# A four-block transformer kernel on one core: splitting into parts ahead of the normalising, and one GpSimd subtraction for four

## The chip, the cores and the metric

The kernel runs on one core of one Trainium2 chip. The metric is the device time of one execution in microseconds (us). A core has TensorE (PE, with its weight loads listed as PEld), VectorE (DVE), ScalarE (ACT), GpSimd (POOL) and SyncE (SP), which here issues the DMAs. Each engine works through its own instructions in program order and waits for others by semaphores.

## The reference, cut to what matters

Four blocks follow each other on x of 8 x 1024 tokens by 256 columns, each of them of the form `x = x + layernorm(block(layernorm(x)))`: softmax attention with low-rank ("latent") projections, a ternary MLP, attention with a quadratic feature map, and a ternary projection. What the change touches are the projections in front of the two attentions.

```python
c_q = x @ W_dq                    # 256 -> 64
Q = (c_q @ W_uq)                  # 64 -> 16 heads x 16
c_kv = x @ W_dkv
K = (c_kv @ W_uk)
V = (c_kv @ W_uv)
...
q = (hidden_states @ Wq.T).reshape(b, t, HEADS, FEAT)
k = (hidden_states @ Wk.T).reshape(b, t, HEADS, FEAT)
v = (hidden_states @ Wv.T).reshape(b, t, HEADS, HD)
mu = x.mean(axis=-1, keepdims=True)      # over the 16 features of a head
var = ((x - mu) ** 2).mean(axis=-1, keepdims=True)
xn = (x - mu) / jnp.sqrt(var + LN_EPS) * gamma + beta      # for q and for k
```

The attentions' matmuls on q and k work in bf16, but with the precision of fp32: each value is stored as the sum of three bf16 parts, high, middle and low.

## The kernel before, in words

The work is a row of passes, one behind the other: weights, latent, attention with softmax, mix, MLP, features, attention without softmax, mix, ternary. x stays in SBUF. The latent pass (`latent_pass`, L470) and the features pass (`features_pass`, L1476) go over 64 tiles of 128 tokens in 16 groups of four tiles; u is the parity of the group and picks one of two buffers, n = 2i + u is the group's number.

A group in the latent pass: VectorE takes the statistics (L153, L157), ScalarE the root (L163), VectorE the inverse (L168) and the normalised rows xn (L174, four instructions of 128x256). TensorE turns them (L182); ScalarE copies them to xt (L573); TensorE projects down (L625); ScalarE copies (L580); TensorE projects up to the heads in four PSUM banks (L634) and to the values (L642). Then comes the split of each of the four chunks of 512 columns: the high part is a cast by ScalarE (L587), VectorE subtracts it from PSUM into rest (L539) and casts rest to the middle part (L542), and GpSimd subtracts that from rest and writes the low part (L555). SP stores values (L500) and parts (L668) to DRAM. VectorE's order is written out by `staggered`: norm of group n+2, then split of group n. ScalarE writes a group's high parts only after the store of the group two before it in the same buffer has landed.

A group in the features pass has the same start (L153 to L182, L1598). TensorE then projects queries, keys and values together (L1654 for each of the four tiles t, 8 matmuls of 512 columns per pair of tiles; L1661 for values). For each tile ScalarE squares the result (L1607) and copies it (L1608), VectorE sums the squares of each head (L1545), the first pair of tiles in `sum_squares(.., 0)`, the second in `sum_squares(.., 1)`. ScalarE takes the root of the variances (L1622), VectorE the reciprocal (L1551) and multiplies it on (L1556, four products of 128x512, in `scale_heads`). TensorE turns the result (L1671, two banks for four chunks), ScalarE scales it by gamma and beta into feat (L1630). Then the split, here with both parts on VectorE and over all 2048 columns at once: cast of feat to the high part (L1563), subtraction into rest (L1566; one buffer), cast to the middle part (L1568); GpSimd subtracts for the low part (L1580).

Each engine's order in the features pass is written out by `lagged`: a list of stages with a lag in rounds, where a round is two groups. A step is one group n of the newest stage:

- VectorE: measure(n), sum_squares(n-2, 0), norm(n), sum_squares(n-2, 1), split(n-4), scale_heads(n-2).
- ScalarE: take_features(n-4), first pair of heads (n-2), root(n), second pair of heads (n-2), root_of_heads(n-2), take_turned(n).
- TensorE: turn_features(n-4), project(n-2), turn(n).

The groups on GpSimd follow in their order, each behind one wait for the middle part.

Of the kernel before, what the change touches and what calls it, by code (L numbers as in the profile page):

```python
# [31 lines left out]
ALU = mybir.AluOpType  # L32
# [111 lines left out]
def wait_alone(eng, sem, value, alone):  # L144

    eng.wait_ge(sem, value)
    eng.sem_inc(alone, 1)  # L147
# [53 lines left out]
def lagged(eng, groups, *stages):  # L201


    rounds, most = groups // 2, max(lag for lag, _ in stages)

    def round_of(i, exists):
        for u in range(2):
            for lag, fn in stages:
                if exists(lag):
                    fn(i - lag, u)  # L210

    for i in range(most):
        round_of(i, lambda lag: lag <= i)
    with eng.Fori(most, rounds) as i:
        round_of(i, lambda lag: True)
    for i in range(rounds, rounds + most):
        round_of(i, lambda lag: i - lag < rounds)
# [23 lines left out]
def of_group(z, x, n):  # L241

    return [x[:, bass.ds(n * z.G + t, 1), :] for t in range(z.G)]
# [226 lines left out]
def latent_pass(nc, z, m, first):  # L470
    G, DC, GROUPS = z.G, z.DC, z.TILES // z.G
    with ExitStack() as ctx:
        def sb(name, shape, dt=F32):
            return [ctx.enter_context(nc.sbuf_tensor(f"l_{name}{u}", shape, dt)) for u in range(2)]
# [3 lines left out]
        parts, rest = sb("parts", [P, PARTS, 4, z.GT], BF16), sb("rest", [P, 4, z.GT])  # L478
# [12 lines left out]
        @block.sync  # L491
        def _(sp):
            for u in range(2):
                sp.sem_inc(stored[u], STORED)

            def store(i, u):
                n = 2 * i + u
                sp.wait_ge(vx_ready, 2 * n + 3)
                for t in range(G):
                    sp.dma_start(m.v_dram[bass.ts(i, z.UPB), :, u * G + t, :].rearrange("g p k -> p g k"),  # L500
                                 vx[u][:, t, :, :].rearrange("p (g h) k -> p g (h k)", g=z.UPB)).then_inc(stored[u], 16)
                sp.wait_ge(low_done, n + 3)
                store_parts(sp, z, m, parts[u], stored[u], i, u)

            for n in range(4):
                store(n // 2, n % 2)
            for u in range(2):
                sp.wait_ge(stored[u], STORED * 2)
            sp.wait_ge(first_set, 4)
            for dst, src in unit_operands(z, m, *first, 0):  # L510
                sp.dma_start(dst, src).then_inc(first_loaded, 16)
            with sp.Fori(2, GROUPS // 2) as i:
                for u in range(2):
                    store(i, u)
            sp.wait_ge(first_loaded, 16 * 15)
            for u in range(2):
                sp.wait_ge(stored[u], STORED * (GROUPS // 2 + 1))
# [28 lines left out]
        @block.gpsimd  # L546
        def _(pool):
            set_rows(z, pool, first[0], first[1], True, first_set, 0)
            pool.sem_inc(low_done, 2)
            with pool.Fori(0, GROUPS // 2) as i:  # L550
                for u in range(2):
                    n = 2 * i + u
                    for j in range(4):
                        wait_alone(pool, mid_done, 4 * n + j + 1, m.alone)
                        last = pool.tensor_tensor(parts[u][:, 2, j, :], rest[u][:, j, :], parts[u][:, 1, j, :],  # L555
                                                  ALU.subtract)
                    last.then_inc(low_done, 1)

        @block.scalar
        def _(act):  # L560
# [110 lines left out]
def set_rows(z, eng, q, k, softmax, step, done):  # L671

    low, high = slice(32, MAIN), slice(STACK, P)
    some, wide = slice(z.HPU // 2, z.HPU), slice(0, z.HPU if softmax else z.HPU // 2)
    for tile, rows, heads, fill in ((q, low, some, 0.0), (q, high, wide, 0.0), (k, low, some, 0.0), (k, high, wide, 1.0)):
        eng.memset(tile[rows, heads, :], fill).then_inc(step, 1)
        done += 1
        eng.wait_ge(step, done)
# [797 lines left out]
def features_pass(nc, z, m):  # L1476
    G, DC, GROUPS, H2 = z.G, z.DC, z.TILES // z.G, 2 * z.H
    W = 2 * z.D
    with ExitStack() as ctx:
        def sb(name, shape, dt=F32):  # L1480
            return [ctx.enter_context(nc.sbuf_tensor(f"g_{name}{u}", shape, dt)) for u in range(2)]
# [6 lines left out]
        parts = sb("parts", [P, PARTS, 4, z.GT], BF16)  # L1488
        rest = ctx.enter_context(nc.sbuf_tensor("g_rest", [P, 4, z.GT], F32))
# [12 lines left out]
        @block.sync  # L1502
        def _(sp):
            for u in range(2):
                sp.sem_inc(v_stored[u], V_STORED)
                sp.sem_inc(stored[u], STORED)

            def store_values(i, u):
                sp.wait_ge(vx_ready, 2 * (2 * i + u) + 3)
                for t in range(G):  # L1510
                    sp.dma_start(m.v_dram[bass.ts(i, z.UPB), :, u * G + t, :].rearrange("g p k -> p g k"),
                                 vx[u][:, t, :, :].rearrange("p (g h) k -> p g (h k)", g=z.UPB)).then_inc(v_stored[u], 16)

            def store_features(i, u):
                sp.wait_ge(low_done, 2 * i + u + 2)
                store_parts(sp, z, m, parts[u], stored[u], i, u)

            staggered(sp, GROUPS, store_values, store_features)
            for u in range(2):
                sp.wait_ge(v_stored[u], V_STORED * (GROUPS // 2 + 1))  # L1520
                sp.wait_ge(stored[u], STORED * (GROUPS // 2 + 1))

        @block.vector
        def _(dve):
            for u in range(2):
                last = dve.memset(vx[u][:, :, :, 16:32], 1.0)
            last.then_inc(ones_ready, 1)
            dve.sem_inc(var_ready, 2)
            dve.sem_inc(rest_done, 2)

            def measure(i, u):
                n = 2 * i + u
                statistics(m, dve, of_group(z, m.x, n), raw[u], mv[u], raw_done, mv_ready, n)

            def norm(i, u):
                n = 2 * i + u
                inverse(dve, sd[u], rs[u], sd_ready, rs_ready, n)
                dve.wait_ge(turned, n + 1)
                normalise(dve, xn[u], of_group(z, m.x, n), mv[u], rs[u]).then_inc(xn_ready, 1)

            def sum_squares(i, u, pair):
                n = 2 * i + u
                for t in (2 * pair, 2 * pair + 1):
                    dve.wait_ge(sq_ready, G * n + t + 1)
                    dve.tensor_reduce(var[u][:, t, :], sq[t % 2][:, :].rearrange("p (h f) -> p h f", f=z.DK), AX.X,  # L1545
                                      ALU.add).then_inc(var_ready, 1)

            def scale_heads(i, u):
                n = 2 * i + u
                dve.wait_ge(hsd_ready, n + 1)  # L1550
                dve.reciprocal(hrs[u][:, :, :], hsd[u][:, :, :]).then_inc(hrs_ready, 1)  # L1551
                dve.wait_ge(hrs_ready, n + 1)
                for t in range(G):
                    view = qk[u][:, t, :].rearrange("p (n d h) -> p n d h", d=z.DK, h=z.HPU)
                    inverses = hrs[u][:, t, :].rearrange("p (n h) -> p n h", h=z.HPU).unsqueeze(2)
                    last = dve.tensor_tensor(view, view, inverses.to_broadcast([P, H2 // z.HPU, z.DK, z.HPU]), ALU.mult)  # L1556
                last.then_inc(qn_ready, 1)

            def split(i, u):
                n = 2 * i + u  # L1560
                dve.wait_ge(feat_ready, 4 * n + 6)
                dve.wait_ge(stored[u], STORED * i + STORED)
                dve.tensor_copy(parts[u][:, 0, :, :], feat[u][:, :, :]).then_inc(high_done, 1)  # L1563
                dve.wait_ge(high_done, n + 1)
                dve.wait_ge(low_done, n + 1)
                dve.tensor_tensor(rest[:, :, :], feat[u][:, :, :], parts[u][:, 0, :, :], ALU.subtract).then_inc(rest_done, 1)  # L1566
                dve.wait_ge(rest_done, n + 3)
                dve.tensor_copy(parts[u][:, 1, :, :], rest[:, :, :]).then_inc(mid_done, 1)  # L1568

            lagged(dve, GROUPS, (0, measure), (1, lambda i, u: sum_squares(i, u, 0)), (0, norm),  # L1570
                   (1, lambda i, u: sum_squares(i, u, 1)), (2, split), (1, scale_heads))

        @block.gpsimd
        def _(pool):
# [259 lines left out]
```

## Time and profile before

| what | value |
|---|---|
| median of 3 runs | 2960.91 us (2954.92 to 2962.0) |
| the profiled execution's own time | 2961.86 us |
| its span in the profile | 2959.7 us |
| PE busy | 2508.8 us, 85% |
| DVE busy | 2276.6 us, 77% |
| ACT busy | 1784.9 us, 60% |
| POOL busy | 577.6 us, 20% |
| mean granted TensorE clock | 0.938 of full speed |

Rows of a timeline read: start in us from the span's start, duration in us, engine, line of the kernel, operation, output <- input, shape, count of instructions merged in the row, and in brackets the idle time ahead of it with what ended it. For merged rows the duration runs from the start of the first to the end of the last; successive instructions of one engine overlap by about 0.08 us. A duration holds the time in which an instruction was issued but could not go on.

### The profile page before, as it was taken

The page shows a single profiled execution, that of the slowest core. Times are in us where ns is not written, and L with a number is a line of the kernel's source. Part 1 is how long each engine was busy: PE and PEld are TensorE (multiplying, and loading weights), DVE is VectorE, ACT ScalarE, POOL GpSimd, SP SyncE. Part 2 cuts the span into 40 slices and gives each one's busy share as a digit, 9 for nine tenths or more (in the row PEclk, how much of TensorE's full clock was granted, in tenths as well). Part 3 has the DMA queues.
Part 4 walks back from the last instruction along what each step waited for, and adds up shares of the span by engine and source line. Part 5 has one row for each costly group of instructions (what it writes and reads, how often), then busy time and mean ns, then how long its engine had stood idle before and what let it go on. Part 6 is the DMA issues. An engine that isn't in the chain of part 4 may idle for free. (4 is left out here: it accounts for less than half of the span.)

```text
span 2959.7 us, 60061 instructions
## 1 busy us (share of the span) xinstructions
PE 2508.8 (85%) x15239; PEld 1160.4 (39%) x15239; DVE 2276.6 (77%) x5893; ACT 1784.9 (60%) x2938; POOL 577.6 (20%) x650
## 2 busy tenths in 40 slices
PE   2687999999999999577999978884899999995656
PEld 1342333333333333254666655553222222222545
DVE  5887888888888888286777767997667666665968
ACT  0452666666666666315777747664677777773446
POOL 0445111111121111230000001222222222222300
PEclk9897999999999999888999999997899999997879
DMA  5495232332323322240000003445644444442403
GB/s 169 155 286 187 83 92 89 91 93 86 107 80 100 94 86 79 85 168 1 0 0 0 0 1 100 156 146 167 161 142 141 137 136 139 140 127 99 142 15 113
DMA packets 243316, 309.97 MB, mean 105 GB/s; under 512 B 39472, under 2 KB 177408, under 8 KB 243200
## 3 DMA queue, kind: packets, MB, share of 16 engines
q1 hardware_dynamic: 242752, 307.50, 33.6%
q10 hardware_dynamic: 448, 1.31, 0.2%
q14 instruction: 91, 0.75, 0.1%
q8 instruction: 25, 0.41, 0.1%
HBM read 181.29 MB, written 126.88 MB: 104 GB/s over the span
## 5 line engine op out<-in xcount | busy, mean ns | idle before, releaser
L893 ACT ACTIVATE a_p<-psum 128x1024 f32<-128x1024 f32 (+3 forms) x768 | 588.1, 813 | 303.0 <-PE psum L996 298.4
L893 ACT ACTIVATE b_p<-psum 128x512 f32<-128x512 f32 (+5 forms) x768 | 453.5, 654 | 164.4 <-PE psum L996 163.5
L948 DVE CUSTOM_DVE_ANT_0 a_dump<-psum,a_bias 128x128 bf16<-128x128 f32 (+3 forms) x1024 | 445.6, 487 | 105.7 <-PE psum L985 74.4
L996 PE MATMUL psum<-b_qs,b_ks 96*128 96x512 bf16 (+7 forms) x1536 | 320.9, 330 | 36.0 <-DMA b_vs<-values 35.7
L946 DVE TENSOR_REDUCE a_peak<-psum 128x1 f32<-128x512 f32 x512 | 326.1, 685 | 21.7 <-PE psum L985 20.2
L1010 PE MATMUL psum<-b_p,b_vs 128*32 128x512 f32 (+3 forms) x3072 | 328.5, 499 | 8.0 <-POOL b_p L866 8.0
L925 DVE COPY b_twin<-psum 128x512 f32<-128x512 f32 (+3 forms) x384 | 213.5, 556 | 146.6 <-PE psum L996 144.9
L985 PE MATMUL psum<-a_ks,a_qs 112*128 112x128 bf16 (+2 forms) x1008 | 294.0, 336 | 37.9 <-DVE a_peak L948 19.9
L866 POOL TENSOR_SCALAR_AFFINE_SELECT a_p<-a_p 128x512 f32<-128x512 f32 x256 | 162.4, 635 | 767.2 <-ACT a_p L893 767.2
L866 POOL TENSOR_SCALAR_AFFINE_SELECT b_p<-b_p 128x512 f32<-128x512 f32 x256 | 162.4, 634 | 455.2 <-DVE b_p L928 440.2
L996 PE MATMUL psum<-a_qs,a_ks 114*128 114x512 bf16 x1008 | 248.0, 328 | 3.4 <-ACT a_p L893 1.8
L928 DVE SCALAR_TENSOR_TENSOR b_p<-psum,b_twin 128x512 f32<-128x512 f32 (+3 forms) x384 | 214.5, 558 | 40.0
L996 PEld LDWEIGHTS psum<-b_qs,b_ks 96*128 96x128 bf16 (+1 forms) x1536 | 110.1, 98 | 339.9 <-issue 173.7
L1444 PE MATMUL psum<-f_xt,w_fc 128*128 128x512 f32 x512 | 223.9, 595 | 4.7 <-ACT f_hid L1385 2.8
L1010 PE MATMUL psum<-a_p,a_vs 128*32 128x512 f32 x2016 | 218.8, 507 | 0.6 <-POOL a_p L866 0.4
L1246 PE MATMUL psum<-wo,m_att 128*128 128x256 f32 x512 | 142.3, 441 | 77.0 <-POOL m_att L1193 74.1
L1580 POOL TENSOR_TENSOR g_parts<-g_rest,g_parts 128x2048 bf16<-128x2048 f32 x16 | 65.2, 4074 | 667.1 <-DVE g_parts L1568 667.1
L985 PEld LDWEIGHTS psum<-a_ks,a_qs 112*128 112x128 bf16 x1008 | 87.2, 97 | 260.3 <-DVE a_peak L948 124.4
L985 PE MATMUL psum<-first_k,first_q 112*128 112x128 bf16 (+3 forms) x528 | 159.3, 348 | 30.1 <-DMA first_v<-values 16.6
L1455 PE MATMUL psum<-w_proj,f_parts 128*128 128x256 bf16 x1536 | 170.3, 273 | 1.4 <-DVE f_scaled L1333 1.4
L1455 PEld LDWEIGHTS psum<-w_proj,f_parts 128*128 128x128 bf16 x1536 | 150.2, 98 | 19.4 <-DVE f_scaled L1333 1.7
L1246 PEld LDWEIGHTS psum<-wo,m_att 128*128 128x128 f32 x512 | 112.8, 226 | 102.8 <-issue 52.4
(202 smaller groups left out, 3752.8 us busy)
## 6 DMA issues: line engine op xcount, KB each, us to landing
qk_parts<-l_parts SPq DMA_DIRECT2D x96, 256.0 KB
qk_parts<-g_parts SPq DMA_DIRECT2D x96, 256.0 KB, 2.8
b_qs<-qk_parts SPq DMA_DIRECT2D x160, 128.0 KB, 2.9
b_ks<-qk_parts SPq DMA_DIRECT2D x155, 128.0 KB, 2.9
values<-l_vx SPq DMA_DIRECT2D x64, 256.0 KB
sums<-a_osb SPq DMA_DIRECT2D x64, 256.0 KB, 2.4
m_num<-sums SPq DMA_DIRECT2D x64, 256.0 KB
m_inv<-reciprocals SPq DMA_DIRECT2D x64, 256.0 KB
```

What stands on the lines that cost most here:

```text
L866: pool.affine_select(out=diag, in_=diag, compare_op=ALU.is_ge, fill=0.0, base=0, pattern=[[0, HPU], [1, P]], channel_multiplier=-1).then_i ...
L893: act.activation(p[s % SLOTS][:, 2 * k:2 * k + heads, q0(s):512], m.psum[:, at:at + heads, q0(s):512], ACT.Exp if softmax else ACT.Square, ...
L925: dve.tensor_copy(twin[s % 2][:, q0(s):512], bank).then_inc(twin_ready, 1)
L928: dve.scalar_tensor_tensor(out=p[s % SLOTS][:, 3, q0(s):512], in0=bank, scalar=1.0 / z.DK, in1=twin[s % 2][:, q0(s):512], op0=ALU.mult, op ...
L946: last = dve.tensor_reduce(dst, piece, AX.X, ALU.max)
L948: last = dve.tensor_tensor_reduce(dump[c % SRING][:, at:at + w], piece, bias[:, 512 - w:], 1.0, NEG, ALU.add, ALU.max, dst)
L985: last = pe.matmul(m.bank[SB + c % SRING][:, at:at + w], qs[r][0:TOP, hd, qt * P:(qt + 1) * P], ks[r][0:TOP, hd, h * 512:h * 512 + w], sta ...
L996: last = pe.matmul(m.bank[score_bank(s, hd)][:, q0(s):512], ks[r][live, hd, kt * P:(kt + 1) * P], qs[r][live, hd, h * 512 + q0(s):(h + 1) ...
L1010: last = pe.matmul(m.bank[OB[h]][32 * hd:32 * hd + 32, q0(s):512], vs[r][:, kt, 32 * hd:32 * hd + 32], p[s % SLOTS][:, hd, q0(s):512], sta ...
L1246: last = pe.matmul(bank, att[u][:, c, t * P:(t + 1) * P], wo[:, c, :], start=(c == 0), stop=(c == DC - 1))
L1444: last = pe.matmul(m.bank[F0 + j % 4], m.w_fc[:, c, j * P:(j + 1) * P], xt[u][:, c, :], start=(c == 0), stop=(c == DC - 1))
L1455: last = pe.matmul(bank, parts[u][:, part, j, t * P:(t + 1) * P], m.w_proj[:, j, :], start=(part == j == 0), stop=(part == PARTS - 1 and j ...
```

## The change

In the latent pass, the four GpSimd subtractions of a group, each behind its own wait for one cast, become one over all 2048 columns behind the wait for the fourth cast. In the features pass, the order of the stages on VectorE becomes measure(n), sum_squares(n-2, 0), split(n-4), norm(n), sum_squares(n-2, 1), scale_heads(n-2).

```diff
@@ latent_pass, gpsimd
             with pool.Fori(0, GROUPS // 2) as i:
                 for u in range(2):
                     n = 2 * i + u
-                    for j in range(4):
-                        wait_alone(pool, mid_done, 4 * n + j + 1, m.alone)
-                        last = pool.tensor_tensor(parts[u][:, 2, j, :], rest[u][:, j, :], parts[u][:, 1, j, :],
-                                                  ALU.subtract)
-                    last.then_inc(low_done, 1)
+                    wait_alone(pool, mid_done, 4 * n + 4, m.alone)
+                    pool.tensor_tensor(parts[u][:, 2, :, :], rest[u][:, :, :], parts[u][:, 1, :, :], ALU.subtract
+                                       ).then_inc(low_done, 1)
@@ features_pass, vector
-            lagged(dve, GROUPS, (0, measure), (1, lambda i, u: sum_squares(i, u, 0)), (0, norm),
-                   (1, lambda i, u: sum_squares(i, u, 1)), (2, split), (1, scale_heads))
+            lagged(dve, GROUPS, (0, measure), (1, lambda i, u: sum_squares(i, u, 0)), (2, split), (0, norm),
+                   (1, lambda i, u: sum_squares(i, u, 1)), (1, scale_heads))
```

## Rows read from the trace of the kernel before

**Rows 1.** The page, part 1: busy time, share of the span and instructions by engine

```profile
PE 2508.8 (85%) x15239; PEld 1160.4 (39%) x15239; DVE 2276.6 (77%) x5893; ACT 1784.9 (60%) x2938; POOL 577.6 (20%) x650
```

**Rows 2.** Busy time by windows, features: engines, then granted clock, DMA share, GB/s

```profile
1827.76:2015.20 187.44, 159.77 (x620) 103.63 (x619) 184.28 (x277) 127.47 (x198) 44.87 (x11) 0.94 0.48 154
```

**Rows 3.** Timeline, features stage: one step of VectorE, with GpSimd's subtraction

```profile
1895.88 1.40 DVE L153 BATCH_NORM_STATS2 g_raw<-x 128x6 f32 x4
...
1898.88 0.17 DVE L168 RECIPROCAL g_rs<-g_sd 128x4 f32<-128x4 f32 x1
1899.09 1.38 DVE L174 TENSOR_SCALAR g_xn<-x,g_mv,g_rs 128x256 f32 x4
...
1900.38 1.27 DVE L1545 TENSOR_REDUCE g_var<-g_sq 128x32 f32<-128x512 f32 x2
...
1901.57 1.22 DVE L1563 CAST g_parts<-g_feat 128x2048 bf16<-128x2048 f32 x1
...
1905.15 1.23 DVE L1568 CAST g_parts<-g_rest 128x2048 bf16<-128x2048 f32 x1
...
1906.30 0.95 DVE L1551 RECIPROCAL g_hrs<-g_hsd 128x128 f32<-128x128 f32 x1
...
1906.56 4.08 POOL L1580 TENSOR_TENSOR g_parts<-g_rest,g_parts 128x2048 bf16<-128x2048 f32 x1 [12.96 <-DVE g_parts L1568]
...
1907.28 5.72 DVE L1556 TENSOR_TENSOR g_qk<-g_qk,g_hrs 128x512 f32<-128x512 f32 x4
...
1912.92 1.39 DVE L153 BATCH_NORM_STATS2 g_raw<-x 128x6 f32 x4
```

**Rows 4.** Timeline: head products beside an idle GpSimd; normalising beside a subtraction (latent)

```profile
1804.53 2.50 DVE L1556 TENSOR_TENSOR g_qk<-g_qk,g_hrs 128x512 f32<-128x512 f32 x4
...
115.74 1.16 POOL L555 TENSOR_TENSOR l_parts<-l_rest,l_parts 128x512 bf16<-128x512 f32 x1
...
116.18 0.87 DVE L174 TENSOR_SCALAR l_xn<-x,l_mv,l_rs 128x256 f32 x1
```

**Rows 5.** Timeline, features stage: TensorE and ScalarE from one normalising to the squares

```profile
1883.49 1.64 PE L182 MATMUL psum<-ident,g_xn 128*128 128x128 f32 x8 [2.03 <-DVE g_xn L174]
...
1900.52 1.09 PE L182 MATMUL psum<-ident,g_xn 128*128 128x128 f32 x8 [1.82 <-DVE g_xn L174]
...
1901.76 0.41 ACT L1622 ACTIVATE g_hsd<-g_var,eps 128x128 f32<-128x128 f32 x1
...
1905.03 3.60 PE L1654 MATMUL psum<-w_qkv,g_xt 128*128 128x512 f32 x8
...
1908.67 0.60 ACT L1607 ACTIVATE g_sq<-psum 128x512 f32<-128x512 f32 x1
```

**Rows 6.** Features: first full step, all its normalising instructions, the last subtraction

```profile
1810.65 0.69 DVE L1545 TENSOR_REDUCE g_var<-g_sq 128x32 f32<-128x512 f32 x1 [1.03 <-ACT g_sq L1607]
...
L174 DVE TENSOR_SCALAR g_xn<-x,g_mv,g_rs x48: 405/408/414, 1812.8 to 2002.3; 128x256 f32 x48
...
2058.56 4.05 POOL L1580 TENSOR_TENSOR g_parts<-g_rest,g_parts 128x2048 bf16<-128x2048 f32 x1 [4.85 <-DVE g_parts L1568]
```

**Rows 7.** Timeline, latent stage: a split beside an idle GpSimd, and one step

```profile
99.09 0.69 DVE L539 TENSOR_TENSOR l_rest<-psum,l_parts 128x512 f32<-128x512 f32 x1
...
103.35 1.40 DVE L153 BATCH_NORM_STATS2 l_raw<-x 128x6 f32 x4
...
188.68 1.39 DVE L153 BATCH_NORM_STATS2 l_raw<-x 128x6 f32 x4
...
188.94 1.16 POOL L555 TENSOR_TENSOR l_parts<-l_rest,l_parts 128x512 bf16<-128x512 f32 x1 [0.46 <-DVE l_parts L542]
...
191.17 1.38 DVE L174 TENSOR_SCALAR l_xn<-x,l_mv,l_rs 128x256 f32 x4
...
192.47 0.68 DVE L539 TENSOR_TENSOR l_rest<-psum,l_parts 128x512 f32<-128x512 f32 x1
...
198.40 1.39 DVE L153 BATCH_NORM_STATS2 l_raw<-x 128x6 f32 x4
```

## The prediction

> **What bounds the kernel now.** The change touches two stages, so the totals of the page [rows 1] say little: TensorE is busy 85% of the span and VectorE 77%, but in the full steps of the features stage the busy time by windows shows VectorE at 184.3 of 187.4 us and TensorE at 159.8 [rows 2]. VectorE bounds that stage; whatever it waits for, or leaves out, counts there.
>
> Next the timeline of one step (one group of 512 tokens) on VectorE [rows 3]. It begins at 1895.88 and the next at 1912.92: 17.04 us. The reader is to see the four head products (L1556, from 1907.28): 5.72 us, where the same four took 2.50 us while GpSimd was idle [rows 4]. GpSimd's low-part subtraction runs from 1906.56 to 1910.64, and the products finish 2.4 us after it. So the two engines exclude each other here, and the present order pays 3.2 us a step for it.
>
> Does the normalising (L174), which the new order puts behind the split, get past GpSimd? The decisive rows are in the latent stage [rows 4]: one subtraction ran from 115.74 to 116.90, and the first normalising instruction, issued at 116.18, took 0.87 us instead of 0.41 and ended at 117.05, 0.15 us behind GpSimd. It does not get past.
>
> **Features: the new order step by step.** Nothing is added or removed; three instructions of the split move ahead of the inverse and the four normalising ones, and of the second pair of sums of squares. No DMA is issued by the moved code; SP's stores wait for the low parts as before.
> - Up to the sums of the first pair nothing changes: the split then starts 3.00 us into the step (1898.88 less 1895.88, where the inverse stands now) [rows 3]. From its first to its last cast 3.58 us (1901.57 to 1905.15).
> - GpSimd starts 1.41 us after the last cast starts (1906.56 less 1905.15) and runs 4.08. The inverse and the first normalising instruction are ready at about the same moment (the next instruction stands 1.15 us after the cast, the inverse takes another 0.21). Which of the two comes first matters little: behind one normalising instruction GpSimd gets its turn. The remaining ones end 0.15 us plus three spacings of 0.324 ((1.38 - 0.41) / 3) behind GpSimd, so 1.41 + 4.08 + 1.12 = 6.6 after the last cast starts; 6.3 if one was already through. I take 6.5.
> - Then the second sums (1.19 to the next instruction), the wait for the square root on ScalarE, which the split used to hide (0.5: 0.42 for the root and two hand-overs of 0.04), the reciprocal 0.98, the four products unhindered 2.5. VectorE alone comes to 3.00 + 3.58 + 6.5 + 1.19 + 0.5 + 0.98 + 2.42 = 18.2 us, 1.1 more than now: the stall of 3.2 is gone, one of 5.1 (6.5 less the 1.4 us of the normalising) has come, not counting the root.
>
> **What is late next.** Normalised rows feed TensorE, which works in program order: transposes of this group, feature transposes (with ScalarE in between), projection. Now the normalising comes early and this chain has slack. After the change it closes a ring: end of normalising, transposes, features, projection, squares, first sums, split, GpSimd, next normalising. Its pieces [rows 3, 5]:
> - End of normalising (1899.09 + 1.38 = 1900.47) to start of the projection (1905.03): 4.56 us. Here the transposes took 1.09; behind a longer gap on TensorE they took 1.64 (at 1883.49), which I read as the lower of its two clock levels: the granted clock is 0.94 of full over the stage [rows 2], so some stretches are at 1.2 GHz. TensorE will now idle some 5 us before each group, so I take 5.0.
> - Start of the projection to the end of the second square (1908.67 + 0.60): 4.24, and 0.65 for its sum: 4.9.
> - Split 3.58, then 6.5 as above.
> Sum 20.0 us, more than VectorE's 18.2. So each step should last 20.0, and VectorE waits nearly 2 us for squares in it.
>
> **The sum for features.** There are 12 normalisings in full steps (48 instructions); the first starts at 1812.8 and ends 1.38 later, at 1814.2, the last ends at 2002.3 + 0.4 = 2002.7: 11 steps of 17.14 [rows 6]. New: the second sum of that first step ends at 1811.34 (1810.65 + 0.69), plus 3.58 and 6.5 is 1821.4, 7.2 later than now. Eleven steps of 20.0 instead of 17.14 add 31.5. Behind the last normalising the old order still owed a split (4.7: 1901.57 to 1906.30), the new one does not; and in the two steps behind it the second sums (1.19 each) now lie in GpSimd's shadow: 7.1 back. Net **+31.6 us** at the end of the stage (GpSimd's last subtraction, now 2062.6). Bounds: steps of 19.2 (the first normalising ahead of GpSimd, fast transposes, 0.3 saved in hand-overs) give +23, steps of 20.9 give +41.
>
> **Latent: one subtraction instead of four.** 64 subtractions and 64 waits become 16 of each. The casts that now wait for GpSimd come free: the four pairs of subtraction and cast take 5.93 us (192.47 to 198.40) with GpSimd running and took 4.26 without (99.09 to 103.35) [rows 7]. That is 1.67 back per group. But the one subtraction takes 4.08 (the same form in the features stage), begins 0.26 us after the statistics (as the last of the four does now: 188.68, 188.94) and so ends 4.34 into the step; the normalising, ready at 2.49, ends at 4.34 + 1.12 = 5.46, and the next split starts at 5.38 instead of 3.79. New step 5.38 + 4.26 = 9.64, old 9.72: gain and loss cancel, about 1 us gained over the stage. The statistics themselves are not delayed (1.39 with GpSimd running beside). At the end the last low part ends about 1.3 us later (4.08 instead of 1.16, less 1.67 from the casts), and the early groups, whose first cast meets the first subtraction, lose about 1. Together **+1.3 us**, between -3 and +6 (stores of low parts start up to 2.9 us later, in a stage where ScalarE has already waited for them).
>
> The Trainium skill (SBUF — State Buffer, "Who interferes with whom") states the lock that these rows show: GpSimd and a VectorE instruction in a 2-port mode, or with two SBUF inputs, exclude each other for a whole instruction. By that rule, the trace agrees (0.15 us behind GpSimd).
>
> **The sum.** 31.6 + 1.3 = 32.9 us, on an execution of 2961.86 (span 2959.7 and 2.2 around it), which is 0.95 above the median of 2960.91. Taken from the median: **2994 us**, 1.1% slower.
>
> **Rivals.**
> - **The normalising passes GpSimd unhindered**, the one that ends faster. It decides from the point where the four normalising instructions end within 1.4 us of their issue. For it: at 0.41 us for 256 columns they are no faster per column than the statistics, so they might use no second path. Against it: the row with 0.87 us. VectorE's ring would be 5.0 + 4.9 + 3.58 + 2.7 = 16.2 a step; 0.95 x 11 = 10.4 back, +3.4 at the front, 7.1 back at the end: -14, and about -3 in latent: 2944 us. Chance 0.07.
> - The Trainium skill has the rule for this rival (VectorE: DVE Perf Modes, "The TRN2 errata — SBUF-src ops pay a fixed extra latency per instruction"): its cycle formula gives an estimate of 0.33 us at one element per cycle and 0.19 at two, and the trace's 0.41 lies nearer the former, a form that by the SBUF page would not meet GpSimd.
> - **The ring does not bind**: TensorE's chain overlaps VectorE's tail more than I think and the step is VectorE's 18.2. +7.2 + 11.7 - 7.1 + 1.3 = +13: 2974 us. For it: nothing is waited for in this place now. Against it: the pieces are in-order work of three engines. Chance 0.13.
> - **The low clock reaches into the projection**: with 5 us of idle per step, part of the eight 512-column matmuls (3.60 us) runs at half speed, up to 1.7 us a step: 21.5 a step, +17: 3011 us. Chance 0.12.
> - Both edits hidden, or cancelling, within noise: 2961 us. Chance 0.03.
>
> **How the numbers follow.** My forecast holds 0.65; its own range is 2982 to 3008 (features +23 to +41, latent -3 to +6, from 2960.9, without both ends at once). To take in the second and part of the third rival the range is 2973 to 3012. About 0.3% (9 us) is what a measurement of this kernel can tell from no change. Faster by more: 0.08; within: 0.04; slower: 0.88.
>
> **What would show it.** In the changed profile the four normalising instructions should last 5 us instead of 1.4 in both stages, the head products 2.5 instead of 5.7, the second sum of squares should wait for ScalarE's square, the period of the statistics should be 20 us in features and stay near 9.7 in latent, casts in latent should be 0.43 throughout, and TensorE's clock in features should fall below 0.94. I am wrong if the normalising takes 1.4 us, or if the step is near 18.

## The result, and the profile after

The changed kernel takes 2998.39 us (median of 4 runs, 2989.97 to 3014.17) where the kernel before took 2959.07 beside it: ratio 1.014, 95% interval 1.0094 to 1.0186. It is slower, by 1.4%. The profiled execution took 3002.19 us, with a span of 3000.1.

First the place of the loss, by the starts of the passes in the two timelines. Features, from VectorE's first instruction to GpSimd's first of the next pass: 302.6 us before (1767.7 to 2070.3), 338.7 after (1771.0 to 2109.8), 36.1 more. The first GpSimd instruction of the softmax attention, behind latent, starts at 263.1 before and 264.2 after: 1.1 more. The passes between the two: 1504.6 and 1506.8, and behind features 889.4 and 890.3; no code changed there, and over the profiled executions of this case the stretch between latent and features, with the same code in all of them, ran from 1496.5 to 1511.0 us. So 37.2 of the 40.4 us of span lie where the code was changed, and experiments are best read by stage.

One full step of the features stage in the changed kernel, as timeline (line numbers are 2 lower than before):

```profile
1899.23 1.23 DVE L1566 CAST g_parts<-g_rest 128x2048 bf16<-128x2048 f32 x1
...
1900.58 5.24 DVE L174 TENSOR_SCALAR g_xn<-x,g_mv,g_rs 128x256 f32 x4
1900.64 4.06 POOL L1578 TENSOR_TENSOR g_parts<-g_rest,g_parts 128x2048 bf16<-128x2048 f32 x1 [16.35 <-DVE g_parts L1566]
...
1905.73 1.27 DVE L1543 TENSOR_REDUCE g_var<-g_sq 128x32 f32<-128x512 f32 x2
1905.87 1.97 PE L182 MATMUL psum<-ident,g_xn 128*128 128x128 f32 x8 [4.60 <-DVE g_xn L174]
...
1907.47 0.95 DVE L1549 RECIPROCAL g_hrs<-g_hsd 128x128 f32<-128x128 f32 x1 [0.47 <-ACT g_hsd L1620]
...
1907.63 1.91 PE L1669 MATMUL psum<-ident,g_qk 128*128 128x128 f32 x8
...
1908.46 2.50 DVE L1554 TENSOR_TENSOR g_qk<-g_qk,g_hrs 128x512 f32<-128x512 f32 x4
...
1909.76 1.63 PE L1669 MATMUL psum<-ident,g_qk 128*128 128x128 f32 x8 [0.22 <-ACT g_feat L1628]
...
1911.23 3.60 PE L1652 MATMUL psum<-w_qkv,g_xt 128*128 128x512 f32 x8
...
1913.78 0.69 DVE L1543 TENSOR_REDUCE g_var<-g_sq 128x32 f32<-128x512 f32 x1 [0.98 <-ACT g_sq L1605]
...
1914.87 0.60 ACT L1605 ACTIVATE g_sq<-psum 128x512 f32<-128x512 f32 x1
...
1915.50 0.69 DVE L1543 TENSOR_REDUCE g_var<-g_sq 128x32 f32<-128x512 f32 x1 [1.03 <-ACT g_sq L1605]
1916.10 1.22 DVE L1561 CAST g_parts<-g_feat 128x2048 bf16<-128x2048 f32 x1
...
1919.68 1.23 DVE L1566 CAST g_parts<-g_rest 128x2048 bf16<-128x2048 f32 x1
```

Read against [rows 3]: the four head products take 2.50 us instead of 5.72, so the old stall is gone. The four normalising instructions take 5.24 instead of 1.38: the new one. The first was issued 0.06 us ahead of GpSimd and still ran behind it. Their end releases TensorE, which had been idle for 4.60 us, and from there the ring can be followed through the transposes, the projection and the squares to the two sums that wait 0.98 and 1.03 us for ScalarE, and to the split. The step, from one last cast to the next, is 20.45 us here.

All normalising instructions of the full steps, by source line (counts, then duration in ns as min/median/max, first and last start):

```profile
L174 DVE TENSOR_SCALAR g_xn<-x,g_mv,g_rs x48: 400/403/4270, 1819.4 to 2048.7; 128x256 f32 x48
```

The first burst ends at 1824.7 (1819.44 + 5.24), the last at 2049.1: 11 steps of 20.40 us, against 17.14 before [rows 6]. Busy time and granted clock of the stage by windows, with the columns of [rows 2], and three of the longest waits from 1810 to 2062 (total us, times, longest; the wait of 2.9 us lies just behind the last full step, in the full steps the longest for squares is 1.0):

```profile
1830.00:2049.00 219.00, 166.38 (x592) 111.93 (x590) 189.54 (x268) 128.91 (x193) 44.66 (x11) 0.84 0.39 124
```

```profile
ACT g_hsd L1620 <- DVE g_var L1543: 61.6, 12, 5.1
...
PE psum L182 <- DVE g_xn L174: 55.2, 12, 4.6
...
DVE g_var L1543 <- ACT g_sq L1605: 26.6, 25, 2.9
```

VectorE is busy 87% of the stretch (189.5 of 219.0), where it was 98%, though the blocked time counts as busy. It now waits for squares in every step. TensorE waits for xn 12 times, 4.6 us each, and its granted clock over the stretch is 0.84 of full instead of 0.94.

In the latent stage, one step after the change, the longer of two kinds that alternate, to be read against [rows 7]:

```profile
187.82 1.40 DVE L153 BATCH_NORM_STATS2 l_raw<-x 128x6 f32 x4
...
188.16 4.07 POOL L554 TENSOR_TENSOR l_parts<-l_rest,l_parts 128x2048 bf16<-128x2048 f32 x1 [5.62 <-DVE l_parts L542]
...
190.31 3.03 DVE L174 TENSOR_SCALAR l_xn<-x,l_mv,l_rs 128x256 f32 x4
193.26 0.68 DVE L539 TENSOR_TENSOR l_rest<-psum,l_parts 128x512 f32<-128x512 f32 x1
...
197.76 1.41 DVE L153 BATCH_NORM_STATS2 l_raw<-x 128x6 f32 x4 [0.18 <-issue]
```

The split takes 4.50 us instead of 5.93, since its casts run free. The stretch from statistics to split takes 5.44 instead of 3.79, since the normalising stands behind GpSimd. In the shorter kind of step the two are 4.24 and 5.11 us (178.47 to 183.58 to 187.82). Six steps later in the stage last 9.65 us each (normalising ends at 174.05 and 231.93), against 9.78 before (171.48 and 230.14 are starts of equal bursts).

### The profile page after: what moved, and what is told of

Read it like the earlier page. It is cut to its first block and busy times, and to the rows that moved or that the text cites. A ratio compares the mean times of both kernels' runs of the same rounds, so it can differ in the third digit from the quotient of the medians.

```text
span 3000.1 us, 59917 instructions
## 1 busy us (share of the span) xinstructions
PE 2523.6 (84%) x15239; PEld 1175.8 (39%) x15239; DVE 2279.6 (76%) x5893; ACT 1792.6 (60%) x2938; POOL 569.1 (19%) x602
## 5 line engine op out<-in xcount | busy, mean ns | idle before, releaser
L983 PE MATMUL psum<-a_ks,a_qs 112*128 112x128 bf16 (+2 forms) x1008 | 296.0, 338 | 38.2 <-DVE a_peak L946 19.2
```

The costliest lines, as they stand in the source:

```text
L983: last = pe.matmul(m.bank[SB + c % SRING][:, at:at + w], qs[r][0:TOP, hd, qt * P:(qt + 1) * P], ks[r][0:TOP, hd, h * 512:h * 512 + w], sta ...
```

## The experiments

Ten kernels, each made from the kernel before. "Stage" is the features stage measured as above (before 302.6, changed kernel 338.7), "step" the mean of the 11 between the ends of the first and the last full normalising (17.14 and 20.40). The first of the 11 can stand apart: 18.2 us in the kernel before, where the others take 17.03. Single runs are used for stages and steps, not for their total.

**1. The features order alone.** The edit is the changed `lagged` line, without the latent edit.

> Only the new order on VectorE in features; latent as before. If my account holds (GpSimd blocks the normalising and the ring through TensorE sets the step), features is all of it: step 20.4 us as in the changed kernel, against 17.1 before, stage 36 us longer, total 2993 to 2998. Rival (the latent edit carries part of the loss): 2975 to 2985 here.

Measured: ratio 1.0119 (1.0084 to 1.0154), step 20.45, stage 339.6, 37.0 us longer. The median of 3003.84 stood beside a median of 2967.91 for the kernel before in that session, higher than expected by as much as the kernel before itself was; the ratio is what counts. Features is the loss.

**2. The latent edit alone.** The edit is the first hunk of the change.

> Only the merged subtraction in latent. My account: freed casts and blocked normalising cancel, within 3 us of the kernel before (2957 to 2965); casts 0.43 us, four normalising instructions 1.9 to 3.0 us instead of 1.4, stage about 1 us longer. Rival (the later stores hold up ScalarE, group after group): 10 us or more slower.

Measured: ratio 1.0015 (0.9991 to 1.0038), no difference that can be told; GpSimd's first instruction behind the stage starts at 264.9, where it is 263.1 in the kernel before and 261.5 to 263.4 in the other kernels with the old latent stage. So it costs some 2 us. Gain and loss cancel, and the later stores hold up nothing large. They do hold up something: ScalarE waited 6.3 us for a store of parts instead of 4.2 (until 164.3 instead of 162.2), and once more for 1.5 us near the end; over the stage its waits for stores are 10.2 us instead of 8.0.

**3. The new order with a short GpSimd instruction.** Left out: low parts of features but for 32 columns (zeros instead). The edit, cut to the subtraction:

```diff
-pool.tensor_tensor(parts[u][:, 2, :, :], rest[:, :, :], parts[u][:, 1, :, :], ALU.subtract)
+pool.tensor_tensor(parts[u][:, 2, 0, 0:32], rest[:, 0, 0:32], parts[u][:, 1, 0, 0:32], ALU.subtract)
```

> New order in features, but GpSimd subtracts 32 of the 2048 columns and the remaining low parts are zeros (set once at the start), so it holds nothing for long. If the lock is the cause, the four normalising instructions last 1.4 us again and the step falls from 20.4 to the ring without GpSimd, 5.0 + 4.9 + 3.6 + 2.7 = 16.2 us; total about 2945. If the order itself is the cause (the lock beside the point), the step stays above 19.

```profile
1897.05 1.23 DVE L1568 CAST g_parts<-g_rest 128x2048 bf16<-128x2048 f32 x1
...
1898.40 1.42 DVE L174 TENSOR_SCALAR g_xn<-x,g_mv,g_rs 128x256 f32 x4
1898.46 0.25 POOL L1584 TENSOR_TENSOR g_parts<-g_rest,g_parts 128x32 bf16<-128x32 f32 x1 [15.45 <-DVE g_parts L1568]
...
1899.88 1.09 PE L182 MATMUL psum<-ident,g_xn 128*128 128x128 f32 x8 [0.79 <-DVE g_xn L174]
...
1904.30 3.60 PE L1658 MATMUL psum<-w_qkv,g_xt 128*128 128x512 f32 x8
...
1908.57 0.69 DVE L1545 TENSOR_REDUCE g_var<-g_sq 128x32 f32<-128x512 f32 x1 [1.03 <-ACT g_sq L1611]
```

The order and all else are the same, the normalising takes 1.42 us, and the step is 15.70, 4.7 less (stage 274.5). So GpSimd's 4.06 us, with all that follows from them, make 4.7 us of a step in this order; what they cost in the old order takes the next experiment. TensorE is idle only 0.79 us, its transposes take 1.09, and end of normalising (1899.82) to projection is 4.48 us, not 5.0, which is why the step is 0.5 below the 16.2 expected.

**4. The old order with the same short instruction.** Left out: the same low parts.

> Order of before, the same small GpSimd subtraction (the remaining low parts are zeros). The head products should last 2.5 us instead of 5.7 and the step fall from 17.1 to about 14.5 (VectorE 13.9, then TensorE's own 14.5 binds); total about 2930. The difference to the run with the new order, 1.7 us a step, is what the ring costs without any lock; if the ring does not bind, both come to about 14.4.

```profile
1902.37 0.69 DVE L1545 TENSOR_REDUCE g_var<-g_sq 128x32 f32<-128x512 f32 x1 [0.55 <-ACT g_sq L1611]
...
1908.67 2.49 DVE L1556 TENSOR_TENSOR g_qk<-g_qk,g_hrs 128x512 f32<-128x512 f32 x4
```

Step 14.5 ((1973.5 - 1814.0) / 11), stage 261.5. The products take 2.49 us. So the kernel before already paid 2.6 us a step for the meeting of the two engines; without it a short wait on the chain through TensorE (0.55) appears. And with no GpSimd to speak of, the new order is still the slower one by 1.2 us a step (15.70 to 14.5; 1.7 were expected): VectorE waits 1.03 us for a square, where it waits 0.55 here, and 0.47 for the root, which here the split hides. So of the 3.3 us a step that the change costs (20.40 less 17.14), 1.2 come with the order alone and 2.1 only together with the long subtraction; of the stage's 36.1 us, 13.0 and 23.1.

**5. The split last.** Latent is as before.

```diff
-            lagged(dve, GROUPS, (0, measure), (1, lambda i, u: sum_squares(i, u, 0)), (0, norm),
-                   (1, lambda i, u: sum_squares(i, u, 1)), (2, split), (1, scale_heads))
+            lagged(dve, GROUPS, (0, measure), (1, lambda i, u: sum_squares(i, u, 0)), (0, norm),
+                   (1, lambda i, u: sum_squares(i, u, 1)), (1, scale_heads), (2, split))
```

> Latent as before; in features VectorE does the split last in its step, behind the head products. GpSimd's 4.1 us then lie beside statistics and the first sums (3.0 us), which the traces show unhindered; the normalising, ready at 3.2, waits until 4.5. Step: 17.04 less 3.2 for the products, plus 1.3 for the normalising, plus 0.5 for the root on ScalarE, which is no longer hidden: 15.6 us. Total 2943 to 2949. Rival: the later split makes the feature transposes or the stores wait and nothing is gained (2955 to 2962).

```profile
1893.87 4.07 POOL L1580 TENSOR_TENSOR g_parts<-g_rest,g_parts 128x2048 bf16<-128x2048 f32 x1 [11.17 <-DVE g_parts L1568]
...
1895.45 1.25 DVE L1545 TENSOR_REDUCE g_var<-g_sq 128x32 f32<-128x512 f32 x2
...
1896.81 2.25 DVE L174 TENSOR_SCALAR g_xn<-x,g_mv,g_rs 128x256 f32 x4
...
1901.70 2.50 DVE L1556 TENSOR_TENSOR g_qk<-g_qk,g_hrs 128x512 f32<-128x512 f32 x4
```

Measured: ratio to the kernel before 0.9928 (0.9907 to 0.9949); 2942.97 beside 2965.67 us. Step 15.43 (the first of the 11 is 17.3, the others are 15.24), stage 283.3, 19.3 us shorter. Statistics and first sums of squares run beside GpSimd at their usual durations, the normalising loses 0.87 us instead of 3.86, the products nothing. This kernel beats both others.

**6. The ring made shorter.** New order; left out: one of the two contraction chunks of queries and keys.

```diff
-for c in range(DC):
-    last = pe.matmul(m.bank[Q0 + t % 2], xt[u][:, c, ...], m.w_qkv[:, c, 0:W], start=(c == 0), stop=(c == DC - 1))
+last = pe.matmul(m.bank[Q0 + t % 2], xt[u][:, 0, ...], m.w_qkv[:, 0, 0:W], start=True, stop=True)
```

> New order in features, latent as before, and TensorE leaves out half of the contraction of queries and keys (one of two chunks), so each of its 512-column projections takes 0.9 instead of 1.7 us. If the ring sets the step, the second square comes 1.7 us earlier and the step falls from 20.4 to 18.7 or less, down to VectorE's own 18.2. If VectorE alone sets it, the step stays at 20.4 and its waits for squares with it.

```profile
1898.72 1.97 PE L182 MATMUL psum<-ident,g_xn 128*128 128x128 f32 x8 [6.91 <-DVE g_xn L174]
...
1902.62 1.97 PE L1670 MATMUL psum<-ident,g_qk 128*128 128x128 f32 x8 [0.22 <-ACT g_feat L1630]
...
1904.38 2.10 PE L1653 MATMUL psum<-w_qkv,g_xt 128*128 128x512 f32 x4
...
1907.70 0.69 DVE L1545 TENSOR_REDUCE g_var<-g_sq 128x32 f32<-128x512 f32 x1 [0.73 <-ACT g_sq L1607]
1908.31 1.22 DVE L1563 CAST g_parts<-g_feat 128x2048 bf16<-128x2048 f32 x1
...
1922.41 1.32 PE L1670 MATMUL psum<-ident,g_qk 128*128 128x128 f32 x8 [0.31 <-ACT g_feat L1630]
```

Step 19.35 ((2034.5 - 1821.6) / 11): 1.1 less than the 20.45 of the same order with the whole projection. The direction is the ring's, the size was missed by 0.6. The rows show why: start of projection to split is 3.93 us instead of 4.87, since ScalarE's square and copy (1.1 us a tile) now pace it; so 0.9 us came off there and not 1.7. The steps of this run are uneven, in turn 19.8, 19.0 and 19.2 us. In the longest, whose rows these are, the second feature transposes and the projection also run slower (1.97 and 2.10 us), and the way from end of normalising (1898.67) to projection is 5.7; in the shortest they take 1.32 and 1.88, and the way is 5.1 (1918.46 to 1923.58). TensorE had been idle 6.9 us ahead of both. The mean of the three kinds is 5.4, as with the whole projection.

**7. The same with the old order.** Left out: the same chunk.

> Order of before with the same half of the contraction left out: VectorE binds and TensorE's chain has slack, so the step stays at 17.0 to 17.1 us and the kernel within 4 us of before. If the step falls by more than 0.5 us, TensorE's chain already mattered before the change.

Step 17.03, unchanged. Before the change TensorE's chain had slack, and shortening it brought nothing; the ring is the change's work. The total of the single run was 2961.04 us. The stage, though, came out 7.5 us shorter (295.1), outside of the full steps.

**8. TensorE's idle time filled, too far.** New order, with ten further matmuls behind each projection:

```diff
+for k in range(10):
+    pe.matmul(m.bank[7], xt[u][:, k % DC, 0:P], m.w_qkv[:, k % DC, 0:W], start=True, stop=True)
```

> New order in features, latent as before; behind each group's projection TensorE does ten more 512-column matmuls into an unused bank, which fill 4.3 us of its idle time ahead of the transposes. If the low clock behind that idle time is a term of the ring, the eight transposes take 1.05 instead of 1.97 us and the way from the end of normalising to the projection falls from 5.4 to 4.8: step 19.8. If it is not, the step stays at 20.4 or grows.

```profile
1895.21 8.75 PE L1665 MATMUL psum<-w_qkv,g_xt 128*128 128x512 f32 x20
...
1903.79 1.04 PE L182 MATMUL psum<-ident,g_xn 128*128 128x128 f32 x8
```

A miss of mine: each fp32 matmul is two records, so ten took 8.75 us, and the transposes started 3.9 us behind the end of normalising (1899.92). The step was 23.0 (GpSimd's starts at 1894.74 and 1917.77). It shows that TensorE is in the ring, since 3.9 us of delay there made the step 2.6 longer (with the transposes quick again), but not what the clock costs. The next run does.

**9. Filled to measure.** `range(5)` in the same place.

> As the run with filled idle time, whose ten matmuls issued twenty records and took 8.75 us, beyond the 4.6 us of idle time, so the transposes stood 3.9 us behind the end of normalising. Now five (ten records, 4.3 us), in features alone. If the lower clock behind TensorE's idle time is a term of the ring, the transposes take 1.05 us, the way from end of normalising to projection 4.6 to 4.8 instead of 5.4, and the step 19.7 instead of 20.4. If it is not, the step stays at 20.4.

```profile
1906.81 4.45 PE L1665 MATMUL psum<-w_qkv,g_xt 128*128 128x512 f32 x10
1911.45 1.27 DVE L1545 TENSOR_REDUCE g_var<-g_sq 128x32 f32<-128x512 f32 x2
1911.58 1.09 PE L182 MATMUL psum<-ident,g_xn 128*128 128x128 f32 x8 [0.32 <-DVE g_xn L174]
...
1914.84 1.33 PE L1673 MATMUL psum<-ident,g_qk 128*128 128x128 f32 x8 [1.30 <-ACT g_feat L1630]
...
1916.00 3.60 PE L1654 MATMUL psum<-w_qkv,g_xt 128*128 128x512 f32 x8
```

Step 19.53 ((2048.2 - 1833.4) / 11), the transposes 1.09 us, end of normalising (1911.52) to projection (1916.00) 4.48, the granted clock 1.00 over the full steps. So 0.9 us of each step is the lower clock behind the idle gap, a part of the 2.1 us of experiment 4. The whole stage is no shorter (342.4): the added work lies open in the first and last steps.

**10. Latent with a short merged subtraction.** Features as before. Left out: low parts of latent but for 32 columns (zeros instead).

> Features as before; latent with one GpSimd subtraction behind the fourth cast, but over 32 of 2048 columns (the remaining low parts are zeros). It parts the two terms of the latent edit: casts stay free (0.43 us) and the normalising is free too (1.4 us). By my account the period of the statistics falls from 9.7 to 8.95, TensorE's own, and the stage is 6 to 9 us shorter than with the whole merged subtraction, which it owes to the blocked normalising. Rival (stores or ScalarE bound the stage): it stays within 2 us.

```profile
181.21 1.38 DVE L174 TENSOR_SCALAR l_xn<-x,l_mv,l_rs 128x256 f32 x4
...
190.16 1.38 DVE L174 TENSOR_SCALAR l_xn<-x,l_mv,l_rs 128x256 f32 x4
```

The period is 8.95 us, as expected, against 9.65 with the whole subtraction: the blocked normalising is what eats the gain from the casts. But the stage is only 3.3 us shorter (261.2 against the mean of 264.2 and 264.9), not 6 to 9, for in its first half ScalarE waits for the stores until 163.0 in any case.

## Why the prediction was right, point by point

- **The normalising is blocked**: shown. 5.24 us in the changed kernel, 1.42 when GpSimd is short (experiment 3). The rival in which it passes unhindered fell. The row with 0.87 us [rows 4] had told it; the duration near one element per cycle, which the Trainium skill's cycle formula (VectorE: DVE Perf Modes, "The TRN2 errata — SBUF-src ops pay a fixed extra latency per instruction") turned into an argument for that rival, did not. The measurement decides: a form of 0.41 us for 256 columns meets GpSimd all the same.
- **Normalising ends 6.5 us behind the last cast's start**: 6.59 (1919.68 to 1926.27). GpSimd ran first in the steps shown; I had left that open.
- **The products, the root on ScalarE, VectorE's own 18.2**: 2.50 us and a wait of 0.47 as put. VectorE's own sum in the changed kernel is the step shown, 20.45, less its two waits for squares (0.98 and 1.03): 18.4. One reading on the way was off: the prediction puts the new stall at 5.1 us (6.5 less 1.4), but the 6.5 begin at the start of the last cast and hold 1.4 us of cast and inverse as well. The stall itself is 3.86 (5.24 less 1.38), and the sum of 18.2 did not use the 5.1.
- **The ring sets the step**: shown from both sides, by the shorter projection (minus 1.1 us with the new order, minus 0.1 with the old) and by the delay of experiment 8.
- **The size of the ring, 20.0**: it measured 20.40. The term that was mis-sized is the first, end of normalising to start of projection: put at 5.0, it is 5.4, of which 0.9 is the lower clock. I had counted the slower transposes but not the slower feature transposes behind them (1.91 and 1.63 us in the changed kernel, 1.04 and 1.33 at the higher clock of experiment 9), nor that all eight transposes would be slow (1.97, where I had read 1.64). Over 11 steps that is 4.4 us, nearly all of what features lost beyond the forecast (36.1 against 31.6). The rival in which the low clock reaches into the projection did not come: its eight matmuls still take 3.60.
- **Front and tail**: the first full normalising ends 7.2 us later from the start of the stage (53.64 against 46.49), as put; from the last normalising to the end of the last subtraction 6.9 us came back (59.9 to 53.0), 7.1 were put. By a partly different way: one of the sums behind the last normalising waited 2.9 us for its square, the products of the next two groups took 3.78, and the last high cast got ahead of GpSimd.
- **Latent, +1.3**: +1.1 in the changed kernel, some +2 alone. The terms came near (split 4.26 put, 4.24 and 4.50 measured in alternate steps; 5.38 put, 5.11 and 5.44 measured), and experiment 10 shows what the blocked normalising costs: without it the period is 8.95.
- **The total**: 2994 forecast, 2998 measured. As a difference to the kernel before it is 32.9 forecast and 39.3 measured; the totals stand closer since the kernel before was 2960.91 when the forecast was made and 2959.07 beside the result. What is left of the span beyond the two stages, some 3 us, lies in passes that did not change and vary by more than that.

## What to carry to other kernels

Two engines that exclude each other make the order of instructions a matter of what stands beside the long one, not of how much work there is: list for each of VectorE's instructions whether it can run beside GpSimd, and put the long GpSimd instruction ahead of those that can. Where a stall is moved, follow who waits for the work behind its new place: here 3.9 us more in the normalising took the place of 3.2 us in the products, and the larger loss, 2.0 of the 3.3 us a step, was that it closed a ring through TensorE and ScalarE that had had slack. Add up the ring as well as the engine, and take the larger.

## What the runs showed of the hardware that I had not expected

- GpSimd does not always win. At the end of the changed stage a cast was issued 0.08 us ahead of it and kept its 1.23 us, and GpSimd took 5.06 instead of 4.05:

```profile
2089.04 1.23 DVE L1561 CAST g_parts<-g_feat 128x2048 bf16<-128x2048 f32 x1
2089.12 5.06 POOL L1578 TENSOR_TENSOR g_parts<-g_rest,g_parts 128x2048 bf16<-128x2048 f32 x1 [7.26 <-DVE g_parts L1566]
```

  In the kernel before, the same cast started 0.01 us behind GpSimd and was held up. And in the latent stage of experiment 5 a normalising instruction started 0.14 us ahead of GpSimd:

```profile
2049.66 4.05 POOL L1580 TENSOR_TENSOR g_parts<-g_rest,g_parts 128x2048 bf16<-128x2048 f32 x1 [7.26 <-DVE g_parts L1568]
2049.67 5.12 DVE L1563 CAST g_parts<-g_feat 128x2048 bf16<-128x2048 f32 x1 [0.19 <-ACT g_feat L1630]
```

```profile
108.24 0.41 DVE L174 TENSOR_SCALAR l_xn<-x,l_mv,l_rs 128x256 f32 x1
...
108.39 1.28 POOL L555 TENSOR_TENSOR l_parts<-l_rest,l_parts 128x512 bf16<-128x512 f32 x1 [21.30 <-issue]
...
108.57 1.25 DVE L174 TENSOR_SCALAR l_xn<-x,l_mv,l_rs 128x256 f32 x1
```

  It kept its 0.41 us, GpSimd took 1.28 instead of 1.15, and the next normalising instruction stood behind GpSimd. Leads of 0.19, 0.23 and 0.30 us in experiments 4, 7 and 3 went the same way, while in the full steps of the changed kernel the lead of 0.06 us was lost every time. So the lead decides, and the form alone does not; where between 0.06 and 0.14 us the turn lies for the normalising is not shown. A burst does not keep GpSimd out: it gets its turn behind the instruction that runs.
- An idle gap on TensorE of 4.6 us per step put it at the lower of its clock levels for part of each step (granted 0.84 over the stage, the eight transposes 1.97 instead of 1.09 us); with the gap filled the grant was 1.00.
- Passes whose code did not change differ by up to 15 us between executions (1496.5 to 1511.0), more than most single edits here are worth. Steps and stage lengths within one trace told the edits apart where totals could not: in the kernel before, the steps behind the first repeat to 0.02 us (in experiment 6 they range from 19.0 to 19.8).
